# The gate of a mixture of experts turned round: padded weights stationary on four column strips, activations moving, then four transposes

### What is the reference?

```python
x = x + relu(concat([LN(x), adj @ LN(x)]) @ weight + bias)     # x 8192x128, adj 8192x8192
xf = LN(x)
H = gelu(xf @ W1 + b1)                                         # 8192 x 512, exact gelu
probs = softmax(H @ Wg + bg)                                   # the gate: Wg 512 x 8
assign = argmax(probs)
out = sum over e of where(assign == e, probs[:, e] * (H @ Wd[e] + bd[e]), 0)
return x + out
```

### Which lines change?

Per block, the gate's four slices of `wgs` (128 by 8, padded with zeros to 128 by 32) are now stationary, one after the other, and `hid` moves, 512 columns each; slice h writes partitions 32h to 32h + 31 of PSUM bank 4. All four products stand at c = 2. ScalarE copies the bank to `turned` at c = 3, adding the gate's bias in the first strip; at c = 5 TensorE transposes `turned` in four pieces into bank 5. VectorE's addition of the bias at c = 7 becomes a sum over the four strips.

```diff
+WG = 32
+        PB = HB + 1
-        wgs = sb("wgs", [P, KH, E], F32, one)
+        wgs = sb("wgs", [P, KH, WG], F32, one)
+        gbias = sb("gbias", [P, 1], F32, one)
-        bgb = sb("bgb", [P, E], F32, one)
 # ScalarE
+            def gate_copy(r):
+                act.wait_ge(part_gate_done, r + 1)
+                act.activation(turned[:], ps[:, PB, :], ACT.Identity, bias=gbias[:]).then_inc(gate_turned, 1)
+
-            def body(b, s):
+            def body(b, s, gated=True):
                 for c in range(NC):
                     behind(b - 1, 1 - s, c)
+                    if gated and c == 3:
+                        gate_copy(b - 2)
                     split_hi(b, c)
...
             for c in range(NC):
                 behind(NB - 1, (NB - 1) % 2, c)
+                if c == 3:
+                    gate_copy(NB - 2)
...
             ln_hi2(1, 1)
+            gate_copy(NB - 1)
             hidden_hi(0, 0)
 # VectorE, route
+                parts = ps[:, GB, :].rearrange("p (t k e) -> p t e k", t=BT, k=KH)[:, :, 0:E, :]
                 if c == 7:
                     dve.wait_ge(w_in, 16 * 4)
                     dve.wait_ge(gate_done, r + 1)
-                    nc.vector.tensor_tensor(lg[:], four, bgb[:].unsqueeze(1).to_broadcast([P, BT, E]),
-                                            ALU.add).then_inc(lg_done, 1)
+                    nc.vector.tensor_reduce(lg[:], parts, AX_X, ALU.add).then_inc(lg_done, 1)
 # TensorE
             def gate_and_count(r, c):
-                if 2 <= c < 2 + KH:
-                    h = c - 2
+                if c == 2:
                     pe.wait_ge(w_in, 16 * 4)
-
-                    pe.wait_ge(gelu_done, r * KH + (h + 1))
+                    pe.wait_ge(gelu_done, r * KH + KH)
+                    for h in range(KH):
+                        last = nc.tensor.matmul(ps[h * WG:(h + 1) * WG, PB, :], wgs[:, h, :], hid[:, h, :],
+                                                start=True, stop=True)
+                    last.then_inc(part_gate_done, 1)
+                if c == 5:
+                    pe.wait_ge(gate_turned, r + 1)
                     for t in range(BT):
-                        last = nc.tensor.matmul(ps[:, GB, t * E:(t + 1) * E], hid[:, h, t * P:(t + 1) * P],
-                                                wgs[:, h, :], start=(h == 0 and t == 0), stop=(h == KH - 1),
-                                                skip_group_check=True)
-                    if h == KH - 1:
-                        last.then_inc(gate_done, 1)
+                        last = nc.tensor.transpose(ps[:, GB, t * P:(t + 1) * P], turned[:, t * P:(t + 1) * P], ident)
+                    last.then_inc(gate_done, 1)
```

More of the change, by code:

```diff
@@ L192, in bass_gnn_moe_kernel @@
         xh_done, xl_done, h_done, gelu_done = sem("xh_done"), sem("xl_done"), sem("h_done"), sem("gelu_done")
-        gate_done, lg_done, mx_done, df_done = sem("gate_done"), sem("lg_done"), sem("mx_done"), sem("df_done")
+        part_gate_done, gate_turned, gate_done, lg_done, mx_done, df_done = sem("part_gate_done"), sem("gate_turned"), sem("gate_done"), sem("lg_done"), sem("mx_done"), sem("df_done")
         ex_done, less_done, cand_done, first_done = sem("ex_done"), sem("less_done"), sem("cand_done"), sem("first_done")
@@ L248, in _ @@
                     sp.dma_start(b1c[:], b1).then_inc(w_in, 16)
-                    sp.dma_start(bgb[:], bg.partition_broadcast(P)).then_inc(w_in, 16)
+                    sp.dma_start(gbias[:], bg).then_inc(w_in, 16)
                     sp.dma_start(wgs[:].rearrange("p k e -> p (k e)"), wg).then_inc(w_in, 16)
@@ L400, in behind @@
                     gelu(q, 3)
-            def body(b, s):
+            def gate_copy(r):
+                act.wait_ge(part_gate_done, r + 1)
+                act.activation(turned[:], ps[:, PB, :], ACT.Identity, bias=gbias[:]).then_inc(gate_turned, 1)
+            def body(b, s, gated=True):
                 for c in range(NC):
                     behind(b - 1, 1 - s, c)
+                    if gated and c == 3:
+                        gate_copy(b - 2)
                     split_hi(b, c)
-            body(1, 1)
+            body(1, 1, gated=False)
             with act.Fori(1, NB // 2) as i:
@@ L1142 @@
         "b1": a["L0_ffn_b1"].reshape(KH, P).T,
-        "wg": a["L0_ffn_Wg"].reshape(KH, P, E).transpose(1, 0, 2).reshape(P, KH * E),
-        "bg": a["L0_ffn_bg"],
+        "wg": np.pad(a["L0_ffn_Wg"].reshape(KH, P, E).transpose(1, 0, 2), ((0, 0), (0, 0), (0, WG - E))).reshape(P, KH * WG),
+        "bg": np.pad(a["L0_ffn_bg"], (0, P - E)).reshape(P, 1),
         "wd": a["L0_ffn_Wd"].reshape(E, KH, P, D).transpose(2, 1, 0, 3).reshape(P, KH * E * D),
```

### What did one profiled run look like?

One profiled execution on the slowest core, in us unless ns is written; L12 is line 12 of the kernel. 1 busy time (PEld: TensorE's weight loads), 2 busy tenths in 40 slices (PEclk: granted clock), 3 DMA queues, 4 the chain that ended last, 5 costly groups with the idle time before them and its releaser, 6 DMA issues.

```text
span 1054.4 us, 18090 instructions
## 1 busy us (share of the span) xinstructions
PE 1010.5 (96%) x5376; PEld 853.2 (81%) x5377; DVE 852.2 (81%) x1434; ACT 765.0 (73%) x1029; POOL 375.1 (36%) x446
## 2 busy tenths in 40 slices
PE   5999999999999999999999999999999998999994
PEld 4777788888888888888888888888888886899994
DVE  4787878787878787878787878888888887898884
ACT  6787787777777777777777767777767675677773
POOL 5772104141414141414141414141323234755554
PEclk9999999999999999999999999999999997999997
DMA  8666999999988989898989998989899974222220
GB/s 310 238 206 244 338 352 327 335 336 329 339 332 336 334 330 339 331 339 333 338 328 336 331 342 329 339 331 336 335 330 341 335 300 132 58 85 71 72 63 20
DMA packets 58960, 294.74 MB, mean 280 GB/s; under 512 B 8857, under 2 KB 19484, under 8 KB 26032
## 3 DMA queue, kind: packets, MB, share of 16 engines
q1 hardware_dynamic: 54432, 285.76, 74.0%
q0 software_dynamic: 4352, 8.53, 2.3%
q10 hardware_dynamic: 144, 0.07, 0.0%
HBM read 285.19 MB, written 9.65 MB: 280 GB/s over the span
## 4 chain that ended last, share of the span: by engine, by line
PE 80%; POOL 7%; DVE 6%; issue 3%; ACT 2%; DMA 2%; POOLq 0%; SPq 0%; DVEq 0%; ACTq 0%
PE ps L908 23%; PE ps L910 22%; PE ps L909 22%; PE ps L983 4%; PE ps L1044 3%; DVE lo L468 3%; ACT hi L321 2%; POOL ms L834 1%; POOL rs L846 1%; PE ps L1045 1%; DVE st L475 1%; PE ps L926 1%; POOL md L835 1%; POOL buckets L859 1%; PE ps L1046 1%
## 5 line engine op out<-in xcount | busy, mean ns | idle before, releaser
L468 DVE TENSOR_TENSOR lo<-raw,hi 128x1024 fp32r<-128x1024 f32 x512 | 610.9, 1222 | 104.1 <-ACT hi L321 90.9
L321 ACT CAST hi<-raw 128x1024 fp32r<-128x1024 f32 x512 | 532.4, 1053 | 175.0 <-PE ps L910 172.8
L908 PE MATMUL ps<-hi,zh 128*128 128x512 f32 x1024 | 411.4, 402 | 11.9 <-DVE lo L468 11.9
L910 PE MATMUL ps<-hi,zl 128*128 128x512 f32 x1024 | 400.3, 391 | 0.0
L909 PE MATMUL ps<-lo,zh 128*128 128x512 f32 x1024 | 399.4, 390 | 0.0
L908 PEld LDWEIGHTS ps<-hi,zh 128*128 128x128 f32 x1024 | 192.4, 188 | 60.5 <-issue 12.7
L910 PEld LDWEIGHTS ps<-hi,zl 128*128 128x128 f32 x1024 | 192.2, 188 | 42.5
L909 PEld LDWEIGHTS ps<-lo,zh 128*128 128x128 f32 x1024 | 192.7, 188 | 37.0
L859 POOL DMA_INDIRECT buckets<-rows,slot x64 | 69.1, 1080 | 202.2 <-DVE slot L618 186.3
L834 POOL TENSOR_TENSOR ms<-st 128x4 f32<-128x4 f32 x32 | 20.0, 625 | 322.5 <-DVE st L475 318.9
L850 POOL TENSOR_TENSOR ex<-cst,df 128x32 f32<-128x32 f32 x16 | 99.7, 6231 | 82.4 <-DVE df L585 82.4
(11 more groups left out here) (113 smaller groups left out, 907.1 us busy)
## 6 DMA issues: line engine op xcount, KB each, us to landing
raw<-in_adj SPq DMA_DIRECT2D x256, 1024.0 KB, 5.3
xg<-in_x SPq DMA_DIRECT2D x32, 256.0 KB, 4.8
rows<-buckets SPq DMA_DIRECT2D x72, 66.0 KB
wdraw<-in_wd SPq DMA_DIRECT2D x1, 2048.0 KB, 7.9
out<-o,ids POOLq DMA_INDIRECT x72
buckets<-rows,slot POOLq DMA_INDIRECT x64, 4.9
buckets<-padrows SPq DMA_DIRECT2D x9, 66.0 KB
bdb<-in_bd SPq DMA_DIRECT2D x1, 512.0 KB, 3.7
```

The costliest lines, as they stand in the source:

```text
L321: act.copy(hi[:, j % HL, :], raw[:, c % RAW, h, :]).then_inc(hi_done, 1)
L468: nc.vector.tensor_tensor(lo[:, j % HL, :], raw[:, c % RAW, h, :], hi[:, j % HL, :].bitcast(F32), ALU.subtract).then_inc(lo_done, 1)
L908: nc.tensor.matmul(dst, ah, bh, start=start, stop=False)
L910: return nc.tensor.matmul(dst, al, bh, start=False, stop=stop)
```

### How fast was the old version?

| | |
|---|---|
| time before, median of 3 runs | 1057.93 us (1057.61 to 1058.5) |
| span of the profiled execution, first to last instruction | 1054.4 us |
| busy, TensorE matmul (PE) | 1010.5 us, 96% |
| busy, VectorE (DVE) | 852.2 us, 81% |
| busy, ScalarE (ACT) | 765.0 us, 73% |
| busy, GpSimd (POOL) | 375.1 us, 36% |
| chain that ended last, by engine | PE 80%, POOL 7%, DVE 6%, issue 3%, ACT 2%, DMA 2% |
| mean granted TensorE clock | 0.988 of full speed |

### Did it help?

New time over old: 1.0367, so slower.

The changed kernel took 1096.97 us (median of four runs, 1093.98 to 1099.13) against 1058.22 us for the kernel before, measured beside it: a ratio of 1.0367, 95% interval 1.0347 to 1.0386. It is 38.7 us slower.

What follows compares the result with a forecast made beforehand. It took the chain from ScalarE's delayed cast to the scalars to bound each block: about 2.9 us more, 41 us over 14 blocks, the tail changing by about a microsecond. It predicted 1096 us, 8 times in 10 between 1072 and 1124.

Steps and rivals of the forecast that it cites:

- The wait that ends last: ScalarE's gate copy delays the seventh half-chunk's cast, then residual, statistics and scalars; a block grows by about 2.9 us.
- the slack of 1.4 us: Thirteenth half-chunk's low part, before the change: ready at 432.2, wanted by TensorE at 433.6.
- half overlap: Gate's eight passes on four strips, partly side by side: 2.2 us; block 2.9 us longer, 41 us over 14 blocks.
- whatever TensorE saves: Claim that a block grows by about 2.9 us regardless of TensorE's saving from the new gate.
- The overlap of the strips: How far the gate's passes run side by side: 0.9 us fully, 3.6 one after the other, 2.2 expected.
- full overlap: Gate's passes side by side on four strips: 0.9 us; block 1.6 us longer, 23 us over 14 blocks.
- TensorE's own work: Old gate 3.8 us a block, against new gate's eight passes, expected 2.2 us, and four transposes, 0.6 us together.

### Why was the prediction right, and where it was not?

The main cause of the measured 38.7 us is the place of ScalarE's new copy in its program order, not the work of the new gate. The copy waits for the gate and stands ahead of the cast of the seventh half-chunk. That brings VectorE's residual 3.0 us and the scalars 2.8 us later into the block. Before the change the low part that stands behind the scalars in VectorE's order, that of the thirteenth half-chunk, was ready 1.4 us before TensorE wanted it; now TensorE pauses 1.9 us for it. Each of the 14 blocks grows by about 1.5 us so, and in 11 of them the clock falls behind the pause, for 1.6 us more. Moving the copy behind two casts, with nothing else changed, gave 1042.3 us instead of 1097.0; putting only such a wait and copy into the kernel before, with the old gate, cost it 16 us (1075.5 against 1059.4).

- *The wait that ends last.* The prediction followed the chain from the cast over residual, statistics and GpSimd to the scalars and set it against the slack of 1.4 us. That held: with the strips fully overlapped it came to a residual 3.0 us later (4.3 with half overlap, less 1.3) and a block 1.6 us longer. Measured were 2.96 us for the residual, and the blocks whose clock stayed up grew from 51.86 to 53.34 us, 1.48 us. That a block grows "whatever TensorE saves" is borne out too: with the wait put into the kernel before and the old gate kept, a block took 53.1 us, almost the same, but with a pause of 0.96 us where the changed kernel has two, of 0.68 and 1.92 us. What the new gate saved on TensorE became pause.
- *The overlap of the strips.* This is the step that failed. From the order of the queue, where each strip's two passes follow each other, the prediction took half overlap, 2.2 us of passes, as the likeliest. The trace shows 1.00 us from the gate's first pass to the next adjacency product, eight passes of 0.605 us each within 1.06 us, close to the 0.9 us that it had for full overlap. The Trainium skill, page "TensorE: Matmul & The Clock Gate", section "Measured speedup vs the span model", gives a speedup of 2.38 for three column tiles of 32 columns. The trace agrees that column strips overlap, here in float32 and with two passes per strip. For full overlap the prediction's own sum was 23 us, 1081 us in all.
- *The clock.* It was not in the sum. Behind the 1.9 us pause the granted clock fell to 0.50 (1.2 GHz) in 11 of 14 gated blocks, and each of these took about 1.6 us longer than the other three: 11 x 1.6 = 17.6 us. The kernel with the pause filled by products that nobody reads, and all else as in the change, took 1079.2 us, close to the 1081 that the chain alone gives. Where the old gate was kept and only the wait added, the pause was 0.96 us and the clock did not fall; so, as far as these runs tell, the time that the new gate saved had a part in the drop, by making the pause longer.
- *The total.* 14 x 1.48 = 20.7 us of longer blocks and 17.6 us of clock are 38.3 us; the profiled span grew by 37.8 (1054.4 to 1092.2). The prediction's sum for half overlap was 14 x 2.9 = 41 us, and it named 1096 us, 38 us more than before, without saying where the other 3 went. It met the time because a block's 2.9 us, taken with too little overlap, happened to stand for 1.48 us of waiting and the unforeseen clock. The direction and the mechanism of the wait were right, the agreement to a microsecond was chance.
- *TensorE's own work.* The saving was forecast as 2.2 to 2.3 us a block with full overlap (3.8 of old gate against 0.9 of passes and 0.6 of transposes). With the copy moved, a block fell by 1.1 us, from 51.9 to 50.8 on average, with a pause left in it that costs about 0.9 us, so about 2.0 us of work were saved: that term was nearly right.

What stays open: why 3 of the 14 blocks kept the higher clock behind a pause as long as in the others. No run tells that.

### What carries over to other kernels?

Where engines run in program order, a small step that waits for another engine holds up everything that stands behind it in its own queue. Look for the work behind it that others need soonest, and put the waiting step behind that work, as far as its own user allows. In this kernel one chunk's difference was worth 55 us, from 3.7% slower to 1.6% faster. When a saving on the busiest engine is weighed, look first at the slack of the slowest chain beside it: once that slack is used up, the rest of the saving becomes waiting. Here 2.0 us of work were saved per block, and with the better order 1.1 us came back.

### What did the runs show of the hardware that was not expected?

Four float32 products with 32 stationary columns, each on its own column strip and each as two passes over 512 columns, took 1.00 us together until the next product started, though the two passes of one strip belong to one product and the program issues the products one after the other.

In the changed kernel a pause of TensorE of 1.87 to 1.94 us, after many microseconds without one longer than 0.7 us, was followed in 11 of 14 blocks by a granted clock of 0.50, with products 0.43 us apart instead of 0.23. Behind pauses of 0.93 to 0.97, 0.59 to 0.79 and 0.28 to 0.36 us, in the kernels that had those instead, the clock stayed at 1.00 from 160 to 860 us. A pause of 1.90 to 1.93 us also stands in the first block, which has no gate, in all five kernels. In the kernel with filled pauses it was followed by the drop (granted clock 0.59 from 125 to 129 us), and that block took 51.6 us where it took 50.0 in the changed kernel; in the other four the clock stayed at 1.00 there. So the drop needs no strips, and a pause of this length can bring it but does not always: 12 of 19 did. A long pause is not the only thing it was seen behind: at the end of the stage with the adjacency products, in the kernel before, the clock fell to 0.50 (884 to 890 us) after a pause of 0.68 us, four transposes and the last gate's products with 8 moving columns.
